# Routing decided for two groups of tiles at a time, and one normalisation split between ScalarE and GpSimd, in a fused Mamba, attention and mixture-of-experts kernel

**Profiler page.** How to read it: one execution, slowest core, us unless ns; L and a number is a source line. 1 busy time by engine, 2 the same in 40 slices (tenths; PEclk the granted TensorE clock), 3 DMA queues, 4 the chain that set the end, 5 groups by cost and what they waited for, 6 DMA issues and landing times. The chain is left out here.

```text
span 1179.6 us, 25832 instructions
## 1 busy us (share of the span) xinstructions
PE 1059.0 (90%) x8346; PEld 883.2 (75%) x8346; DVE 1031.7 (87%) x1971; ACT 1008.6 (86%) x2143; POOL 897.8 (76%) x648
## 2 busy tenths in 40 slices
PE   7798989899999999999999999879878877999990
PEld 3577877778878888788787887867555555989990
DVE  6699999899999999999999999998579887667773
ACT  3979899899999999999999999986579985678882
POOL 2588898889999999999899998978216666445455
PEclk9899999999999999999999999989899998999995
DMA  5544343333433333333334233343366657876640
GB/s 161 170 127 117 95 135 102 112 107 100 125 101 121 123 98 118 97 120 119 106 117 120 90 109 99 108 144 106 80 157 167 166 143 197 269 228 235 231 162 26
DMA packets 154914, 156.57 MB, mean 133 GB/s; under 512 B 47232, under 2 KB 101250, under 8 KB 154782
## 3 DMA queue, kind: packets, MB, share of 16 engines
q1 hardware_dynamic: 149438, 142.30, 40.9%
q0 software_dynamic: 5344, 12.63, 3.0%
HBM read 111.42 MB, written 23.20 MB: 114 GB/s over the span
## 5 line engine op out<-in xcount | busy, mean ns | idle before, releaser
L1180 POOL TENSOR_TENSOR cm<-rows_or_blocks 128x1024 f32<-128x1024 f32 x256 | 604.0, 2371 | 84.4 <-DVE rows_or_blocks L994 82.7
L994 DVE TENSOR_TENSOR_SCAN rows_or_blocks<-abuf,hstate,bank_pair 128x512 f32<-128x512 f32 x512 | 612.2, 1260 | 23.6 <-PE bank_pair L523 7.7
L546 PE MATMUL bank_pair<-ident,cm 128*128 128x128 f32 x2048 | 252.6, 273 | 1.2 <-POOL cm L1180 1.2
L546 PEld LDWEIGHTS bank_pair<-ident,cm 128*128 128x128 f32 x2048 | 229.4, 141 | 2.7 <-POOL cm L1180 2.2
L790 ACT ACTIVATE abuf<-delta,aneg 128x512 f32<-128x512 f32 x256 | 166.5, 713 | 8.2 <-DVE rows_or_blocks L994 8.1
L790 ACT ACTIVATE abuf<-xg_or_delta,aneg 128x512 f32<-128x512 f32 x256 | 166.9, 713 | 6.7 <-DVE rows_or_blocks L994 5.9
L526 PE MATMUL bank_pair<-ident,ub 128*128 128x128 f32 x1024 | 142.0, 278 | 32.1 <-DVE rows_or_blocks L994 20.0
L526 PEld LDWEIGHTS bank_pair<-ident,ub 128*128 128x128 f32 x1024 | 115.7, 142 | 61.7 <-issue 29.4
L441 PE MATMUL bank_pair<-xnT,rows_or_blocks 128*128 128x512 f32 x256 | 125.0, 605 | 4.6 <-DVE xnT L967 2.6
L2457 POOL DMA_INDIRECT out<-res,tokens x71 | 73.4, 1034 | 68.4 <-DVE res L2428 47.8
L801 ACT ACTIVATE ub<-vs_or_uT,bT 128x256 f32<-128x256 f32 x256 | 108.6, 498 | 0.2
(11 more groups left out here) (301 smaller groups left out, 1955.5 us busy)
## 6 DMA issues: line engine op xcount, KB each, us to landing
rows_or_blocks<-c_rows SPq DMA_DIRECT2D x256, 256.0 KB, 3.2
w_of_tile<-w SPq DMA_DIRECT2D x71, 256.0 KB, 2.5
rows_or_blocks<-routed SPq DMA_DIRECT2D x71, 128.5 KB, 2.8
xres<-in_x SPq DMA_DIRECT2D x24, 256.0 KB, 3.8
xT_and_rstd<-in_xt SPq DMA_DIRECT2D x16, 257.5 KB, 3.7
x_rows<-x1t SPq DMA_DIRECT2D x16, 256.0 KB, 3.6
xg_or_delta<-x_rows SPq DMA_DIRECT2D x16, 256.0 KB
v_rows<-vs_or_uT SPq DMA_DIRECT2D x16, 256.0 KB
```

The costliest lines, as they stand in the source:

```text
L546: mm = pe.matmul(ps_y[j // 2][:, (j % 2 * CH + c) * P:(j % 2 * CH + c + 1) * P], cm[:, n % CM_RING, c, j * P:(j + 1) * P], ident[:, :], is ...
L994: dve.tensor_tensor_scan(hbuf[:, n % RING, c, :], abuf[:, n % RING, c, :], ps_bx[n % 2 * CH + c][:, :], hstate[:, bass.ds(g * (NST * CH) + ...
L1180: pool.tensor_tensor(cm[:, n % CM_RING, :, :], hbuf[:, n % RING, :, :], c, ALU.mult).then_inc(s_cm, 1)
```

**Timings so far.**

| | before |
|---|---|
| median of 3 runs | 1179.86 us (1178.63 to 1180.71) |
| profiled execution, its own time | 1181.34 us |
| its span in the profile | 1179.6 us |
| PE, DVE, ACT, POOL busy | 90%, 87%, 86%, 76% |
| mean granted TensorE clock | 0.973 |

**Task.**

```python
def ffn(x):                                    # x1 of the kernel, 8192 rows in all
    x = layernorm(x)                           # first norm: statistics in b_stats, b_root
    y = layer_norm(x + mha(x), g1, be1)        # second norm: r1_stats, r1_root, norm1
    z = layer_norm(y + moe(y), g2, be2)
    return z                                   # out = x1 + layernorm(z)

def moe(y):
    idx = argmax(y @ Wg.T)                     # choose: one expert of 8 for each row
    for e in range(8):
        h = relu(y @ W1[e] + b1[e])
        out = out + (idx == e) * (h @ W2[e] + b2[e])
```

**Change tried.**

`choose`, `ranks` and `place` act on a pair of groups (eight tiles, `PT = 2 * GT`), at the slots that the pair's second group had; the scatter of a pair's first group moves from slot 21 to 23 of its group, that of the second from 21 to 22. The early table is made from ten groups in place of nine, and its steps stand four slots later; the experts still start at slot 65. Four operations of VectorE that read a pair of PSUM banks, one bank at a time, take both banks in one instruction. Of the four tiles of the second norm the first two are made by GpSimd, the other two by ScalarE as before; `rstd1` and `shift1` get a second buffer.

```diff
-EARLY_GROUPS = 9
+EARLY_GROUPS = 10
...
-    rstd1 = sb("b_rstd1", [P, GT])
+    rstd1 = sb("b_rstd1", [P, 2, GT])
-    shift1 = sb("b_shift1", [P, GT])
+    shift1 = sb("b_shift1", [P, 2, GT])
...
+    def by_bank(v):
+        return v.rearrange("p (h i) d -> p h i d", h=2)
+    def pair_of(s, q):
+        return [j // 2 for j in due(s, q) if j % 2 == 1]
...
-        def ranks(j):
+        def ranks(p):
...
-            counted = a2[:, 0:GT * EXPERTS]
+            counted = a2[:, 0:PT * EXPERTS]
             pe.matmul(counted, before[:, :], hot_h[:, :, :], start=True, stop=False)
-            for i in range(1, GT):
+            for i in range(1, PT):
                 pe.matmul(counted[:, i * EXPERTS:], ones[:, :],
-                          hot_h[:, i - 1:i, :].broadcast_to([P, GT - i, EXPERTS]), start=False, stop=False)
+                          hot_h[:, i - 1:i, :].broadcast_to([P, PT - i, EXPERTS]), start=False, stop=False)
...
-            for j in due(s, 17):
-                ranks(j)
-            if s in (51, 52):
-                early_table(s - 51)
-            if s == 55:
+            for p in pair_of(s, 17):
+                ranks(p)
+            if s in (55, 56):
+                early_table(s - 55)
+            if s == 59:
                 early_table(2)
...
         def r1_root(j):
...
+            if j >= 2:
+                act.wait_ge(S["r1_by_pool"], j - 1)
+            root(rstd1[:, j % 2, :], mv1[:, :, 1], S["r1_rstd"], 3 * j)
         def norm1(j):
...
-            for i in range(GT):
-                a = act.activation(pk[:, j % DEEP, i, 0:D], r1[:, j % 2, i, :], ACT.Identity, bias=shift1[:, i:i + 1],
-                                   scale=rstd1[:, i:i + 1])
+            for i in range(POOL_TILES, GT):
+                a = act.activation(pk[:, j % DEEP, i, 0:D], r1[:, j % 2, i, :], ACT.Identity, bias=shift1[:, j % 2, i:i + 1],
+                                   scale=rstd1[:, j % 2, i:i + 1])
...
         def copy_v(j):
...
-            for h in range(2):
-                i = dve.tensor_tensor(vs[:, j % 2, 2 * h:2 * h + 2, :], wide(v_pair)[:, h, :, 0:D],
-                                      w["rows"][:, 0, :].unsqueeze(1).broadcast_to([P, 2, D]), ALU.add)
+            i = dve.tensor_tensor(by_bank(vs[:, j % 2, :, :]), wide(v_pair)[:, :, :, 0:D],
+                                  w["rows"][:, 0:1, :].unsqueeze(1).broadcast_to([P, 2, 2, D]), ALU.add)
...
         def residual(j):
...
+                dve.wait_ge(S["r1_by_pool"], j - 1)
-            for h in range(2):
-                i = dve.tensor_tensor(r1[:, j % 2, 2 * h:2 * h + 2, :], wide(o_pair)[:, h, :, 0:D],
-                                      xb[:, j % DEEP, 2 * h:2 * h + 2, :], ALU.add)
+            i = dve.tensor_tensor(by_bank(r1[:, j % 2, :, :]), wide(o_pair)[:, :, :, 0:D], by_bank(xb[:, j % DEEP, :, :]),
+                                  ALU.add)
...
-        def choose(j):
-            chosen = lg[:, j % 2, :, :]
+        def choose(p):
+            chosen = lg[:, :, :, :].rearrange("p a i e -> p (a i) e")
...
-            dve.wait_ge(S["lg_ready"], 2 * j + 2)
+            dve.wait_ge(S["lg_ready"], 4 * p + 4)
...
-        def place(j):
+        def place(p):
+            first = 2 * (p % 2)
...
-            dve.tensor_copy(desti[:, j % DEEP, :], dest[:, :]).then_inc(S["row_ids"], 1)
-            dve.tensor_copy(pk[:, j % DEEP, :, 2 * D].bitcast(I32), shared["ids"][:, j * GT:(j + 1) * GT])\
-               .then_inc(S["row_ids"], 1)
+            dve.tensor_copy(desti[:, first:first + 2, :].rearrange("p a i -> p (a i)"), dest[:, :]).then_inc(S["row_ids"], 1)
+            dve.tensor_copy(pk[:, first:first + 2, :, 2 * D].bitcast(I32),
+                            shared["ids"][:, p * PT:(p + 1) * PT].rearrange("p (a i) -> p a i", a=2)).then_inc(S["row_ids"], 1)
...
-            for j in due(s, 16):
-                choose(j)
-            for j in due(s, 18):
-                place(j)
+            for p in pair_of(s, 16):
+                choose(p)
+            for p in pair_of(s, 18):
+                place(p)
...
+        def norm1_part(j):
+            pool.wait_ge(S["r1_rstd"], 3 * j + 3)
+            if j >= DEEP:
+                pool.wait_ge(S[f"rows_scattered{j % DEEP}"], 16 * GT * (j // DEEP))
+            pool.sem_inc(carrier, 1)
+            for i in range(POOL_TILES):
+                a = pool.tensor_scalar(pk[:, j % DEEP, i, 0:D], r1[:, j % 2, i, :], rstd1[:, j % 2, i:i + 1],
+                                       shift1[:, j % 2, i:i + 1], ALU.mult, ALU.add)
+            a.then_inc(S["r1_by_pool"], 1)
...
         def scatter(j):
-            pool.wait_ge(S["dest_ready"], j + 1)
+            pool.wait_ge(S["dest_ready"], j // 2 + 1)
...
+            pool.wait_ge(S["r1_by_pool"], j + 1)
...
             for j in later(s, -6, 2):
                 norm_part(j)
+            for j in due(s, 15):
+                norm1_part(j)
             for j in due(s, 14):
                 scale_logits(j)
             for j in due(s, -3):
                 with_bias(j)
-            for j in due(s, 21):
-                scatter(j)
+            for j in due(s, 23) + due(s, 22):
+                if s - 4 * j == (23, 22)[j % 2]:
+                    scatter(j)
```

More of the change, by code:

```diff
@@ L1336, in attention @@
     pk = sb("pk", [P, DEEP, GT, ROW])
[L1337 to L1341, removed]
+    PT = 2 * GT
+    lmax = sb("lmax", [P, PT])
+    eq = sb("eq", [P, PT, EXPERTS])
+    eqr = sb("eqr", [P, PT, EXPERTS])
+    rmax = sb("rmax", [P, PT])
+    hot_h = sb("hot_h", [P, PT, EXPERTS], BF16)
     picked = sb("picked", [P, EXPERTS])
@@ L1344, in attention @@
     cum_h = sb("cum_h", [P, EXPERTS], BF16)
-    pose = sb("pose", [P, GT, EXPERTS])
-    dest = sb("dest", [P, GT])
+    pose = sb("pose", [P, PT, EXPERTS])
+    dest = sb("dest", [P, PT])
     desti = sb("desti", [P, DEEP, GT], I32)
@@ L1544, in project_o @@
             mm.then_inc(S["attn_projected"], 1)
-        def ranks(j):
[L1547 to L1553, removed]
+        def ranks(p):
+            pe.wait_ge(S["one_hot"], p + 1)
+            if p >= 1:
+                pe.wait_ge(S["carried"], 3 * p)
+                pe.wait_ge(S["row_ids"], 5 * (p - 1) + 1)
+                if 2 * p == EARLY_GROUPS:
                     pe.wait_ge(S["early_chain"], EARLY_STEPS)
@@ L1557, in ranks @@
                 pe.wait_ge(S["w1_folded"], EXPERTS)
-            counted = a2[:, 0:GT * EXPERTS]
+            counted = a2[:, 0:PT * EXPERTS]
             pe.matmul(counted, before[:, :], hot_h[:, :, :], start=True, stop=False)
-            for i in range(1, GT):
+            for i in range(1, PT):
                 pe.matmul(counted[:, i * EXPERTS:], ones[:, :],
-                          hot_h[:, i - 1:i, :].broadcast_to([P, GT - i, EXPERTS]), start=False, stop=False)
-            pe.matmul(counted, ones[:, :], cum_h[:, :].unsqueeze(1).broadcast_to([P, GT, EXPERTS]),
+                          hot_h[:, i - 1:i, :].broadcast_to([P, PT - i, EXPERTS]), start=False, stop=False)
+            pe.matmul(counted, ones[:, :], cum_h[:, :].unsqueeze(1).broadcast_to([P, PT, EXPERTS]),
                       start=False, stop=True).then_inc(S["ranks_counted"], 1)
@@ L1585, in early_table @@
             if part == 0:
-                pe.wait_ge(S["carried"], 3 * EARLY_GROUPS)
+                pe.wait_ge(S["carried"], 3 * EARLY_GROUPS // 2)
                 pe.matmul(a2[:, 2 * P:2 * P + EXPERTS], ones[:, :], cum_h[:, :], start=True, stop=True).then_inc(S["table_summed"], 1)
@@ L1592, in early_table @@
             else:
-                pe.wait_ge(S["row_ids"], 5 * EARLY_GROUPS + 1)
+                pe.wait_ge(S["row_ids"], 5 * (EARLY_GROUPS // 2 - 1) + 1)
                 pe.wait_ge(S["early_chain"], EARLY_STEPS - 1)
@@ L1601, in late_table @@
             if part == 0:
-                pe.wait_ge(S["carried"], 3 * GROUPS)
+                pe.wait_ge(S["carried"], 3 * GROUPS // 2)
                 pe.matmul(a2[:, 0:EXPERTS], ones[:, :], cum_h[:, :], start=True, stop=True).then_inc(S["table_summed"], 1)
@@ L1658, in root @@
         def root(out, var, s_out, before):
-            act.activation(out[:, :], var, ACT.Ln, bias=eps1[:, 0:1]).then_inc(s_out, 1)
+            act.activation(out, var, ACT.Ln, bias=eps1[:, 0:1]).then_inc(s_out, 1)
             act.wait_ge(s_out, before + 1)
-            act.activation(out[:, :], out[:, :], ACT.Exp, scale=-0.5).then_inc(s_out, 1)
+            act.activation(out, out, ACT.Exp, scale=-0.5).then_inc(s_out, 1)
         def b_root(j):
@@ L1668, in b_root @@
                 act.wait_ge(S["xn_by_pool"], j - 2)
-            root(rstd, mv[:, :, 1], S["b_rstd"], roots(j))
+            root(rstd[:, :], mv[:, :, 1], S["b_rstd"], roots(j))
         def r1_root(j):
@@ L1675, in r1_root @@
                 act.wait_ge(S["lg_ready"], 2 * (j - 1) + 1)
-            root(rstd1, mv1[:, :, 1], S["r1_rstd"], 3 * j)
+            if j >= 2:
+                act.wait_ge(S["r1_by_pool"], j - 1)
```

(83 more changed lines are left out.)

**Effect.**

| | before | after |
|---|---|---|
| median, both kernels on the same chips (26 runs each) | 1178.69 us (1174.7 to 1181.79) | 1183.2 us (1177.14 to 1187.17) |
| profiled execution: own time, span | 1181.34, 1179.6 us | 1182.6, 1180.9 us |
| PE, DVE, ACT, POOL busy | 90%, 87%, 86%, 76% | 90%, 87%, 84%, 77% |
| mean granted TensorE clock | 0.973 | 0.973 |

The account below looks back on a forecast made before the run. VectorE, with ScalarE just behind, was taken to bound the attention stage; 0.6 us for each of roughly eleven groups (6.5 us) plus 0.3 us in the experts' stage took 1179.9 to 1173 us, 1168.5 to 1178 in 8 of 10 cases.

Parts of the forecast that it names:

- VectorE sets the period, about 1.35 us a group comes off it: Attention stage: VectorE, almost without waits, sets the 9.73 us group period; less choosing, placing and merged operations, about 8.4 us.
- TensorE and ScalarE stop the period near 8.6 us: Attention stage: TensorE and ScalarE with their handovers keep the full 1.35 us from coming, period near 8.6 us.
- Loaded groups of 9.6 us alternate with 8.6, mean 9.1: Attention stage: routing falls whole into every second group, so periods of about 9.6 and 8.6 us alternate, mean 9.1.
- the forecast's own prices: VectorE estimates: 1.2 us for a pair's choosing, 1.6 us for its placing; merged operations save 0.3 us a group.
- the forecast 0.6: Saving of 0.6 us for each of roughly eleven groups between 880 and 985 us, 6.5 us in all.
- still inside: GpSimd in the attention stage: its work rises from 6.6 to about 7.5 us a group, claimed to fit the period.
- the way to the other side: GpSimd's queue delays TensorE's normalised rows, adding 0.4 us to each period: 1184 us; chance of slower 0.06.
- The experts' stage keeps its length: Stage behind attention: full of matmuls, so it keeps its length; 0.3 us counted there.

**Why the prediction was wrong.**

The forecast was 1173 us, 6.8 us faster; the kernel became about 4 us slower (1183.2 against 1178.7 us).

**The main cause.** The change reorders GpSimd's queue: its scatters and two new norm tiles stand ahead of the `xb` addition (GpSimd's 1.3 us preparation of the residual's second input). Thus GpSimd's arithmetic on SBUF runs just when VectorE issues small instructions that read two SBUF tensors, and these are held until GpSimd lets go: the second norm's shift took 2.23, 1.16, 1.17 and 1.86 us in four groups in place of 0.15, the early table's scan 1.64 in place of 0.17. With only the scatters moved behind `xb` and all the work of the change kept, the kernel took 1175.8 us, 7.4 us less. With only the shift rewritten so that it reads one SBUF tensor, beside the same GpSimd operations, it took 1179.1 us, 4.1 us less.

The Trainium skill, SBUF — State Buffer, section Who interferes with whom, states that a VectorE instruction with two SBUF inputs contends with a GpSimd instruction that reads SBUF, through ports that they share, where one of the two blocks fully. The traces agree that they contend: the shift took 0.15 us beside a scatter, 1.2 to 2.2 us beside GpSimd's arithmetic, and 0.57 us for four instructions that read one tensor and a scalar column beside the same arithmetic. How long a hold lasts depends on how the two meet, and no run gives a rule for it.

The sign was already in the trace of the kernel before. While the stage fills, two of its shifts run beside `xb`, take 0.57 and 0.59 us in place of 0.15, and end with it; one of them, with VectorE's row first:

```profile
844.46 0.57 DVE L1765 SCALAR_TENSOR_TENSOR b_shift<-b_mv,b_rstd 128x4 f32<-128x4 f32 x1
```

```profile
843.74 1.27 POOL L2077 TENSOR_TENSOR xb<-xn_or_u,row_params 128x512 f32<-128x512 f32 x1 [1.71 <-ACT xn_or_u L1654]
```

**The second place.** The early table's second step moved to a slot where VectorE has no choosing to do, so it arrives early, waits 2.07 us for TensorE's count, and runs the held scan. The subtraction of the maximum (`less_max`) stands behind it; TensorE's output projection needs that, and TensorE stood still for 3.2 us. With that step moved behind `less_max` and nothing else changed, the kernel took 1179.8 us, 3.4 us less. The two repairs overlap: moving the scatters also mends the scan (its group takes 10.06 us in place of 12.94) and gains 7.4, near the 4.1 and 3.4 of the others together.

Point by point:

- *VectorE sets the period, about 1.35 us a group comes off it.* Right in work, as far as the rows tell: a pair's choosing takes 1.16 us where nothing holds it (1.2 was forecast, for 1.00 in each group before) and its placing 1.27 (1.6 forecast). VectorE's busy time in 90 us fell from 80.03 to 75.06, and 5.8 of that is the held part of the shifts; the rest is about 1.2 us a group less.
- *TensorE and ScalarE stop the period near 8.6 us.* The floor is 9.04 us, in every kernel with pairs, also with the second norm wholly on ScalarE, which gives ScalarE 0.87 us more a group and GpSimd as much less. The rows show a loop that takes these 9.04 us: score and projection matmuls, ScalarE's copies of the keys (2.8 us), the values' matmuls, and VectorE's additions back to the next scores. I had added up busy times and not followed that loop. That it is this loop is read from the rows; no run shortened it.
- *Loaded groups of 9.6 us alternate with 8.6, mean 9.1.* The alternation is right. The 9.6 did not follow from the forecast's own prices, which give about 10.0 (9.73 less 0.3 for the operations made one, plus 2.8 for a pair's routing less 2.27 for a group's). Measured, both sizes are 0.1 to 0.5 us longer than forecast: without the long holds 9.69 to 10.13 and 9.04 us. The mean over eight groups from the sixth on is 9.47, against 9.77 before, so 0.30 us a group in place of the forecast 0.6. With the scatters behind `xb` the change gained 3.2 us, about half of the forecast.
- *The step that failed* is that GpSimd's extra work, 6.6 to 7.5 us a group, is "still inside" and so costs nothing. Its busy time was inside; where its operations fall was not looked at, and the sum has no term for VectorE waiting beside them. That term measured 7.4 us (1183.2 less 1175.8), more than the whole forecast gain. I named GpSimd's queue as the way to the other side and put 1184 us on it, but by another mechanism, late rows for TensorE that add 0.4 us to each period; the chance of slower was 6 in 100. The loss came through VectorE and in single groups, so that 1184 lies near the measured 1183.2 is luck.
- *The experts' stage keeps its length.* Right: from the 16th group's scores to the end it took 195.9 us before and 194.5 after, in one execution each.
- Pairing itself earned little: with the two-bank operations and the shared norm but groups one at a time the kernel took 1176.2 us and 9.54 us a group; pairs with the queue in order took 1175.8 us, within the spread of the runs. Work taken from every group and put whole into every second one hits VectorE's limit in one and the 9.04 us loop in the next.

**What to carry to other kernels.**

Before work is moved to GpSimd or its queue is reordered, look at what VectorE runs in the same microseconds: a tiny VectorE instruction with two SBUF operands can cost the length of GpSimd's operations beside it (2.23 us in place of 0.15), and a form with one SBUF tensor and a scalar column did not (at most 0.22 us). A stall of this kind hides in an instruction's own duration (median 153 ns, maximum 2232 ns on one line), not in idle time, so compare longest with median before reading waits. Batching the work of two steps into one saves fixed cost only up to the next limit of the light step; take the mean of both steps' limits, not of their loads.

**What the runs showed of the hardware that was not expected.**

One hold can outlast several GpSimd operations: VectorE's shift began at 905.87 us beside the norm tiles, stayed through `xb` (to 907.64) and ended at 908.10, where the first of GpSimd's next two tiles ends. GpSimd's operations followed one another without a gap. Still VectorE does get a turn between two of them at times: in the same trace an instruction of the choosing with two SBUF inputs starts at 884.66 beside the first of two GpSimd tiles (884.48 to 885.38 together) and takes 0.36 us in place of 0.23. What decides between the two was not isolated. The recorded starts don't order the engines finely either: the held scan is recorded from 977.01 us, the `xb` beside it only from 977.31, with a scatter up to 977.30. A scatter is not free of this in every row: one two-input instruction with only a scatter recorded beside it took 0.47 us in place of 0.22 (925.35).

The changed kernel's runs spread over 10 us (1177.1 to 1187.2), those of the kernel before over 7 (1174.7 to 1181.8). Holds that depend on how two queues happen to meet would do that; this was not tested.
